# Eight-core recommendation tower: the first x blocks issued by ScalarE, the later x blocks and the parameters paced by other chunks, and the last centring in two instructions

## The chip, the cores and the metric

The kernel runs on all 8 cores of one Trainium2 chip. Each core works on its own 256 of the 2048 rows and reads its own copy of all weights; the cores exchange nothing. The metric is the device time in microseconds (us) of the slowest core. TensorE does the matrix products, ScalarE and VectorE the elementwise work, GpSimd some small vectors and part of the transfers, SyncE most of the transfers.

## The reference

```python
linear_out = x @ linear_w + linear_b
deep_out = silu(x @ deep1_w + deep1_b)
deep_out = silu(deep_out @ deep2_w + deep2_b)
cross_term = x * (x @ cross_w.T) + cross_b
cross_out = cross_term @ proj_w + proj_b
combined = concatenate([linear_out, deep_out, cross_out], axis=-1)      # 2048 x 3072
combined = (combined - bn_mean) * rsqrt(bn_var + 1e-3) * bn_gamma + bn_beta
out = silu(combined @ out_w + out_b)                                    # 2048 x 1024
out = (out - mean(out)) * rsqrt(var(out) + 1e-6) * ln_gamma + ln_beta   # over each row
```

x is 2048 x 1024, every square weight is 1024 x 1024, out_w is 3072 x 1024; all is float32.

## The kernel before, in words

**Precision.** Every factor is held as a high part in TensorE's rounded fp32 format and a low part that carries the rest. ScalarE makes the high part (a copy, L426 for x, L430 and L438 for weights), VectorE the low part (a subtraction, L529 for x, L534 and L542 for weights). A product is three matmuls: high by high and high by low in one of 512 columns (L299), and low by high in one of 256 columns (L304).

**Chunks.** The weights come as 64 chunks of 128 x 1024 (512 KB) through six raw buffers and six split buffers. The first layer (deep1, chunks 0 to 7) is ordered so that work can start early: a pair of chunks 2j and 2j+1 holds the weights for the two x blocks 2j and 2j+1 (the even chunk for output tiles 0 to 3, the odd one for tiles 4 to 7). An x block is 128 x 256 (128 KB); there are eight. So x blocks 2 and 3 are needed from chunk 2 on, blocks 4 and 5 from chunk 4 on, blocks 6 and 7 from chunk 6 on. The chunks 0 to 7 come in 17 pieces (the list LEAD): chunk 0 in pieces of 128, 128 and 256 KB, the rest in halves of 256 KB. Pieces of odd chunks have rows of 1 KB, those of even chunks rows of 2 KB. A half chunk is four steps of TensorE.

**Who loads what.** SyncE issues x block 0, the first two pieces, x block 1, and then the other pieces of the stream in order (L264 and L283). From chunk 6 on each piece waits until the chunk six places before it is split, since it takes its raw buffer. GpSimd issues the x blocks 2 to 7 (L691), two at a time: blocks 2 and 3 when x block 0 is split, 4 and 5 when chunk 0 is split (`split_count(0)` pieces), 6 and 7 when chunk 1 is split (`split_count(1)`). The parameters `prm` (68 KB: biases, batch norm) follow at once (L692). GpSimd then computes scale and shift from them and at L713 waits for TensorE to be through with the eighth chunk counted in `chunk_done`.

**ScalarE's order in the first layer** is that of the pieces, an x block's split ahead of the first piece that needs it. Before that it loads its function table and runs one small activation (L442). Every wait is in program order, so a late x block also holds the weights that stand behind it.

**From chunk 8 on** TensorE runs through the other four layers and the output layer without a program-order change. The end of the kernel is a row mean and variance (L632, L637), the centring (L642: subtract the mean, multiply by ln_gamma), the scaling by rstd with ln_beta added (L651), which GpSimd provides (L721, L722), and the store (L291). For the second 128 rows the output stands in three PSUM pieces of 512, 256 and 256 columns in banks 2, 4 and 5.

Of the kernel before, what the change touches and what calls it, by code (L numbers as in the profile page):

```python
# [17 lines left out]
ROWS, D = 2048, 1024  # L18
# [31 lines left out]
Z_PIECES = ((0, 0, 512, 0), (0, 512, 1024, 1), (1, 0, 512, 2), (1, 512, 768, 4), (1, 768, 1024, 5))  # L50
# [11 lines left out]
X_PIECES = tuple((k, k + 1) for k in range(K))  # L62
# [8 lines left out]
def lead_steps(piece):  # L71

    c, lo, hi = piece
    for at in range(lo, hi, P):
        if c % 2:
            yield 2 * (c // 2) + at // P % 2, WIDE + at // (2 * P)
        else:
            yield 2 * (c // 2) + at // (WIDE * P), at // P % WIDE


def split_count(c):

    return sum(piece[0] <= c for piece in LEAD) + max(c + 1 - K, 0)


def rec_tower(nc, x_t, stream, params, rows, out):
    ctx = ExitStack()
    with ctx:  # L88
        def sb(name, shape, dt=F32):
            return ctx.enter_context(nc.sbuf_tensor(name, shape, dt))  # L90

        def sem(name):
            return ctx.enter_context(nc.semaphore(name))
# [12 lines left out]
        x_raw = sb("x_raw", [P, K, R])  # L106
# [8 lines left out]
        y = sb("y", [P, RT, D])  # L115
        out_bias = sb("out_bias", [P, D])
        ln_gamma = sb("ln_gamma", [P, D])
# [10 lines left out]
        mv = sb("mv", [P, RT, 2])  # L128
        rstd = sb("rstd", [P, RT])
        bank = ctx.enter_context(nc.psum_tensor("bank", [P, 8, N], F32))  # L130

        prm_loaded = sem("prm_loaded")
        x_loaded = [sem(f"x_loaded{i}") for i in range(len(X_PIECES))]
# [9 lines left out]
        w_ready = sem("w_ready")  # L143
# [19 lines left out]
        y_centred = sem("y_centred")  # L163
# [6 lines left out]
        def z_out(piece):  # L170
            r, lo, hi, b = piece
            return bank[:, b, 0:hi - lo]
# [29 lines left out]
        def x_piece_of(k):  # L202
            return next(i for i, (lo, hi) in enumerate(X_PIECES) if lo <= k < hi)

        def lead(tensor, i):

            c, lo, hi = LEAD[i]
            return tensor[:, c % RAW, lo:hi]

        def x_with(i):  # L210

            blocks = {k for k, _ in lead_steps(LEAD[i])} - {k for p in LEAD[:i] for k, _ in lead_steps(p)}
            return sorted({x_piece_of(k) for k in blocks})
# [43 lines left out]

        @block.sync
        def _(sp):
            def load_x(i):  # L260
                lo, hi = X_PIECES[i]
                if lo > 1:
                    return
                sp.dma_start(x_raw[:, lo:hi, :], x_t[lo:hi].rearrange("k p r -> p k r")).then_inc(x_loaded[i], 16)  # L264

            def lead_source(i):

                c, lo, hi = LEAD[i]
                if c % 2:
                    pair = stream[WIDE + lo // (2 * P):WIDE + hi // (2 * P), :, c // 2 * 2 * P:(c // 2 + 1) * 2 * P]  # L270
                    return pair.rearrange("m p n -> p m n")
                return stream[c // 2, :, lo:hi]

            def lead_target(i):

                return lead(w_raw, i).rearrange("p (m n) -> p m n", n=2 * P) if LEAD[i][0] % 2 else lead(w_raw, i)

            for i, (c, _, _) in enumerate(LEAD):
                for piece in x_with(i):
                    load_x(piece)  # L280
                if c >= RAW:
                    sp.wait_ge(w_ready, split_count(c - RAW))
                sp.dma_start(lead_target(i), lead_source(i)).then_inc(lead_loaded[i], 16)  # L283
            for c in range(K, CHUNKS):

                sp.wait_ge(w_ready, split_count(c - RAW))
                sp.dma_start(w_raw[:, c % RAW, :], stream[c]).then_inc(w_loaded[c % RAW], 16)
            for i, (r, lo, hi) in enumerate(STORES):

                sp.wait_ge(y_final, i + 1)  # L290
                sp.dma_start(out[r * P:(r + 1) * P, lo:hi], y[:, r, lo:hi]).then_inc(y_stored, 16)  # L291
            sp.wait_ge(y_stored, 16 * len(STORES))
# [129 lines left out]
        def _(act):  # L422
# [15 lines left out]
                nc.scalar.activation(w_split[:, c % SPLIT, 0, :], w_raw[:, c % RAW, :], ACT.Copy).then_inc(w_hi, 1)  # L438


            act.wait_ge(ones_ready, 1)
            nc.scalar.activation(table_warm[:, :], ones[:, 0:1], ACT.Silu)  # L442
            for i, (c, _, _) in enumerate(LEAD):
                for piece in x_with(i):
                    split_x_hi(piece)
                if c >= SPLIT:
                    wait_chunk_used(act, c - SPLIT)
                split_lead_hi(i)
# [64 lines left out]
            for i, piece in enumerate(Z_PIECES):  # L513
                r, lo, hi, _ = piece
# [10 lines left out]
        def _(dve):  # L525
# [108 lines left out]
            def centre(r):  # L634

                dve.wait_ge(stats_ready, D // Q * (r + 1))
                nc.vector.bn_aggr(mv[:, r, :], stats[:, r, :, :].rearrange("p h s -> p (h s)")).then_inc(mv_ready, 1)  # L637
                dve.wait_ge(mv_ready, r + 1)

                parts = [(z_out(p), p[1], p[2]) for p in Z_PIECES if p[0] == 1] if r else [(y[:, 0, :], 0, D)]  # L640
                for part, lo, hi in parts:
                    nc.vector.scalar_tensor_tensor(out=part, in0=part, scalar=mv[:, r, 0:1], in1=ln_gamma[:, lo:hi],  # L642
                                                   op0=ALU.subtract, op1=ALU.mult).then_inc(y_centred, 1)

            def finish(i):

                r, lo, hi = STORES[i]
                part = z_out(Z_PIECES[i]) if r else y[:, r, lo:hi]
                dve.wait_ge(y_centred, i if r else 1)
                dve.wait_ge(rstd_ready, r + 1)  # L650
                nc.vector.scalar_tensor_tensor(out=y[:, r, lo:hi], in0=part, scalar=rstd[:, r:r + 1],  # L651
                                               in1=ln_beta[:, lo:hi], op0=ALU.mult, op1=ALU.add).then_inc(y_final, 1)
# [19 lines left out]
        @block.gpsimd  # L672
        def _(pool):
            links = [0]

            def link(ins):

                ins.then_inc(pool_chain, 1)
                links[0] += 1
                pool.wait_ge(pool_chain, links[0])  # L680

            for i, (lo, hi) in enumerate(X_PIECES):
                if lo < 2:
                    continue
                if lo == 2:
                    pool.wait_ge(x_ready, 1)
                elif lo % 2 == 0:
                    pool.wait_ge(w_ready, split_count(lo // 2 - 2))  # L690
                pool.dma_start(x_raw[:, lo:hi, :], x_t[lo:hi].rearrange("k p r -> p k r")).then_inc(x_loaded[i], 16)  # L691
            pool.dma_start(prm[:, :], params).then_inc(prm_loaded, 16)  # L692
            link(nc.gpsimd.memset(exps[:, :], -0.5))
            link(nc.gpsimd.memset(bn_eps[:, :], BN_EPS))
            link(nc.gpsimd.memset(ln_eps[:, :], LN_EPS))


            pool.wait_ge(prm_loaded, 16)
            tt = nc.gpsimd.tensor_tensor
            link(tt(scale[:, :], prm[:, VAR:VAR + 3 * K], bn_eps[:, :], ALU.add))  # L700
            link(tt(scale[:, :], scale[:, :], exps[:, :], ALU.pow))
            link(tt(scale[:, :], scale[:, :], prm[:, GAMMA:GAMMA + 3 * K], ALU.mult))
            link(tt(shift[:, 0:K], prm[:, LIN_B:LIN_B + K], prm[:, MEAN:MEAN + K], ALU.subtract))
            link(tt(shift[:, K:2 * K], bn_eps[:, K:2 * K], bn_eps[:, K:2 * K], ALU.subtract))
            link(tt(shift[:, K:2 * K], shift[:, K:2 * K], prm[:, MEAN + K:MEAN + 2 * K], ALU.subtract))
            link(tt(shift[:, 2 * K:3 * K], prm[:, PROJ_B:PROJ_B + K], prm[:, MEAN + 2 * K:MEAN + 3 * K],
                    ALU.subtract))
            link(tt(shift[:, :], shift[:, :], scale[:, :], ALU.mult))
            tt(shift[:, :], shift[:, :], prm[:, BETA:BETA + 3 * K], ALU.add).then_inc(bn_ready, 1)


            pool.wait_ge(chunk_done, K)
            pool.dma_start(out_bias[:, :], rows[2:3, :].to_broadcast([P, D])).then_inc(ln_loaded, 16)  # L713
            pool.dma_start(ln_gamma[:, :], rows[0:1, :].to_broadcast([P, D])).then_inc(ln_loaded, 16)
            pool.dma_start(ln_beta[:, :], rows[1:2, :].to_broadcast([P, D])).then_inc(ln_loaded, 16)
            pool.wait_ge(ln_loaded, 48)

            for r in range(RT):

                pool.wait_ge(mv_ready, r + 1)  # L720
                link(tt(rstd[:, r:r + 1], mv[:, r, 1:2], ln_eps[:, :], ALU.add))  # L721
                tt(rstd[:, r:r + 1], rstd[:, r:r + 1], exps[:, 0:1], ALU.pow).then_inc(rstd_ready, 1)  # L722
# [43 lines left out]
```

## Time and profile before

| | |
|---|---|
| time, median of 3 runs | 194.84 us (194.71 to 194.9) |
| the profiled execution | 195.3 us, span of its slowest core 193.3 us |
| spans of the cores in it | 191.6 to 193.3 us |
| TensorE busy | 184.0 us (95%) |
| VectorE, ScalarE, GpSimd busy | 129.6, 110.8, 16.4 us |
| moved by DMA | 37.47 MB, mean 194 GB/s |
| chain that ended last | PE 85%, DMA 7%, SyncE's queue 4%, DVE 2% |

The engines' busy times overlap, so their sum says nothing of the end. The chain is the line of work, followed back from the last instruction, in which each step released the next; a change that moves no step of that chain moves no time. The span runs from the first to the last instruction of a core; the time of the run is 2.0 us more than the slowest span.

### The profile page before, as it was taken

How to read it: one execution, taken by the hardware profiler on the slowest of the kernel's cores; microseconds unless marked ns; L12 is line 12 of the kernel's file. 1: busy time of each engine (PE TensorE's matmuls, PEld its weight loads, DVE VectorE, ACT ScalarE, POOL GpSimd, SP SyncE). 2: the span in 40 equal slices, each digit the busy share in tenths (PEclk: the TensorE clock that was granted, in tenths of full speed). 3: DMA queues.
4: the chain of work that ended last, by engine and by line, in shares of the span. 5: the costliest groups of instructions: out<-in, count | busy, mean ns of one | idle time of the engine just before them, and what ended most of it. 6: DMA issues, size and time to landing. Idle time of an engine off the chain costs nothing.

```text
span 193.3 us, 2704 instructions; the slowest of 8 cores (191.6 to 193.3 us)
## 1 busy us (share of the span) xinstructions
PE 184.0 (95%) x974; PEld 159.0 (82%) x974; DVE 129.6 (67%) x203; ACT 110.8 (57%) x192; POOL 16.4 (8%) x30
## 2 busy tenths in 40 slices
PE   7799899999999999999999999999999999999960
PEld 7688788888888888888888888888888888888850
DVE  1265589769999787789876777844543455363684
ACT  3365589789997866789567656843344333421120
POOL 0260591210000000000000000000000000000310
PEclk9999999999999999999999999999999999999997
DMA  3999999999977967556887676689765670000023
GB/s 33 301 268 299 322 295 277 314 220 218 336 275 237 241 191 213 147 186 204 213 278 204 191 205 175 182 213 298 216 181 187 199 210 3 0 0 0 3 109 109
DMA packets 13309, 37.47 MB, mean 194 GB/s; under 512 B 1440, under 2 KB 4256, under 8 KB 13296
## 3 DMA queue, kind: packets, MB, share of 16 engines
q1 hardware_dynamic: 12544, 34.87, 61.3%
q0 software_dynamic: 752, 2.43, 5.3%
q8 instruction: 8, 0.13, 0.3%
q14 instruction: 5, 0.04, 0.1%
HBM read 36.25 MB, written 1.05 MB: 193 GB/s over the span
## 4 chain that ended last, share of the span: by engine, by line
PE 85%; DMA 7%; SPq 4%; DVE 2%; issue 1%; ACT 1%; DVEq 0%
PE bank L368 30%; PE bank L372 16%; PE bank L385 11%; PE bank L390 11%; PE bank L387 11%; DMA w_raw<-stream 7%; SPq L283 3%; PE bank L299 3%; PE bank L304 1%; DVE y L651 1%; DVE bank L642 1%; SPq L264 0%; ACT w_split L430 0%; DVE stats L632 0%; DVEq L88 0%
## 5 line engine op out<-in xcount | busy, mean ns | idle before, releaser
L542 DVE TENSOR_TENSOR w_split<-w_raw,w_split 128x1024 fp32r<-128x1024 f32 x56 | 68.5, 1224 | 35.3 <-ACT w_split L438 35.2
L438 ACT ACTIVATE w_split<-w_raw 128x1024 fp32r<-128x1024 f32 x56 | 58.8, 1052 | 28.7 <-PE bank L390 28.0
L368 PE MATMUL bank<-x_split,w_split 128*128 128x512 f32 x128 | 32.0, 392 | 0.0
L368 PEld LDWEIGHTS bank<-x_split,w_split 128*128 128x128 f32 x128 | 23.1, 189 | 4.1
L299 PE MATMUL bank<-x_split,w_split 128*128 128x512 f32 x64 | 19.3, 400 | 1.6 <-ACT w_split L430 1.6
L372 PEld LDWEIGHTS bank<-x_split,w_split 128*128 128x128 f32 x128 | 17.5, 190 | 1.2
L372 PE MATMUL bank<-x_split,w_split 128*128 128x256 f32 x128 | 17.8, 282 | 0.0
L534 DVE TENSOR_TENSOR w_split<-w_raw,w_split 128x512 fp32r<-128x512 f32 (+1 forms) x17 | 11.1, 662 | 7.5 <-ACT w_split L430 7.4
L368 PE MATMUL bank<-h_split,w_split 128*128 128x512 f32 x64 | 16.0, 392 | 0.0
L368 PE MATMUL bank<-cross_split,w_split 128*128 128x512 f32 x64 | 16.0, 392 | 0.0
L464 ACT ACTIVATE lows<-bank,shift,scale 128x256 f32<-128x256 f32 x16 | 9.0, 561 | 10.9 <-PE bank L372 10.9
L430 ACT ACTIVATE w_split<-w_raw 128x512 fp32r<-128x512 f32 (+1 forms) x17 | 10.0, 602 | 7.4 <-DMA w_raw<-stream 7.2
L299 PEld LDWEIGHTS bank<-x_split,w_split 128*128 128x128 f32 x64 | 11.1, 188 | 3.8 <-ACT w_split L430 2.1
L721 POOL TENSOR_TENSOR rstd<-mv,ln_eps 128x1 f32<-128x1 f32 x2 | 1.4, 702 | 146.7 <-DVE mv L637 146.7
L387 PE MATMUL bank<-w_split,h_split 128*128 128x512 f32 (+1 forms) x38 | 13.5, 356 | 0.0
L385 PE MATMUL bank<-w_split,h_split 128*128 128x512 f32 (+1 forms) x38 | 13.5, 356 | 0.0
L368 PEld LDWEIGHTS bank<-h_split,w_split 128*128 128x128 f32 x64 | 11.5, 189 | 2.1
L368 PEld LDWEIGHTS bank<-cross_split,w_split 128*128 128x128 f32 x64 | 11.5, 189 | 2.1
L390 PE MATMUL bank<-w_split,h_split 128*128 128x512 f32 (+1 forms) x38 | 12.9, 355 | 0.0
L387 PE MATMUL bank<-w_split,deep_norm 128*128 128x512 f32 x32 | 12.5, 389 | 0.0
L385 PE MATMUL bank<-w_split,deep_norm 128*128 128x512 f32 x32 | 12.5, 389 | 0.0
L385 PE MATMUL bank<-w_split,proj_norm 128*128 128x512 f32 x32 | 12.4, 389 | 0.0
(75 smaller groups left out, 276.2 us busy)
## 6 DMA issues: line engine op xcount, KB each, us to landing
w_raw<-stream SPq DMA_DIRECT2D x56, 512.0 KB, 4.9
w_raw<-stream SPq DMA_DIRECT2D x15, 256.0 KB, 11.1
x_raw<-x_t POOLq DMA_DIRECT2D x6, 128.0 KB, 7.6
out<-y SPq DMA_DIRECT2D x3, 256.0 KB, 2.3
out_bias<-rows POOLq DMA_DIRECT2D x1, 512.0 KB, 8.4
ln_gamma<-rows POOLq DMA_DIRECT2D x1, 512.0 KB, 10.7
ln_beta<-rows POOLq DMA_DIRECT2D x1, 512.0 KB, 15.0
x_raw<-x_t SPq DMA_DIRECT2D x2, 128.0 KB, 4.5
```

Of the source, the lines that this page charges most:

```text
L283: sp.dma_start(lead_target(i), lead_source(i)).then_inc(lead_loaded[i], 16)
L299: return nc.tensor.matmul(bank[:, b, :], w, act[:, k, :, :].rearrange("p h r -> p (h r)"), start=k == 0, stop=k == K - 1)
L368: nc.tensor.matmul(bank[:, t % BANKS, :], hi[:, k, :], source[layer][:, k, :, :].rearrange("p h r -> p (h r)"), start=k == 0, stop=False)
L372: last = nc.tensor.matmul(bank[:, t % BANKS, 0:R], lo[:, k, :], source[layer][:, k, 0, :], start=False, stop=k == K - 1)
L385: nc.tensor.matmul(z_out(p), hi, w_hi_part[:, p[1]:p[2]], start=q == first, stop=False, skip_group_check=joins)
L387: nc.tensor.matmul(z_out(p), hi, w_lo_part[:, p[1]:p[2]], start=False, stop=False, skip_group_check=joins)
L390: last = nc.tensor.matmul(z_out(p), lo, w_hi_part[:, p[1]:p[2]], start=False, stop=q in stops or p is WHOLE and q == tail - 1, skip_group_ ...
L430: nc.scalar.activation(lead(w_split[:, :, 0, :], i), lead(w_raw, i), ACT.Copy).then_inc(w_hi, 1)
L438: nc.scalar.activation(w_split[:, c % SPLIT, 0, :], w_raw[:, c % RAW, :], ACT.Copy).then_inc(w_hi, 1)
L464: done = nc.scalar.activation(low, part, ACT.Identity, bias=shift[:, at:at + 1], scale=scale[:, at:at + 1])
L534: nc.vector.tensor_tensor(lead(w_split[:, :, 1, :], i), lead(w_raw, i), lead(w_split[:, :, 0, :], i).bitcast(F32), ALU.subtract).then_inc( ...
L542: nc.vector.tensor_tensor(w_split[:, c % SPLIT, 1, :], w_raw[:, c % RAW, :], w_split[:, c % SPLIT, 0, :].bitcast(F32), ALU.subtract).then_ ...
```

## The change

It does four things.

1. x blocks 0 and 1 are issued by ScalarE ahead of its table load, no longer by SyncE. SyncE's first transfer is the first weight piece.
2. GpSimd issues x blocks 6 and 7 when chunk 2 is split instead of chunk 1. Blocks 2 to 5 keep their waits.
3. GpSimd issues the parameters when chunk 4 is split instead of right behind x block 7.
4. The centring of the second 128 rows is two instructions instead of three: the two pieces of 256 columns are taken by one instruction that runs over both banks. What the last stage waits for is counted accordingly.

```diff
@@ SyncE
-            def load_x(i):
-                lo, hi = X_PIECES[i]
-                if lo > 1:
-                    return
-                sp.dma_start(x_raw[:, lo:hi, :], x_t[lo:hi].rearrange("k p r -> p k r")).then_inc(x_loaded[i], 16)
...
             for i, (c, _, _) in enumerate(LEAD):
-                for piece in x_with(i):
-                    load_x(piece)
                 if c >= RAW:
@@ ScalarE
+            for i in (0, 1):
+                lo, hi = X_PIECES[i]
+                act.dma_start(x_raw[:, lo:hi, :], x_t[lo:hi].rearrange("k p r -> p k r")).then_inc(x_loaded[i], 16)
             act.wait_ge(ones_ready, 1)
             nc.scalar.activation(table_warm[:, :], ones[:, 0:1], ACT.Silu)
@@ VectorE
-                parts = [(z_out(p), p[1], p[2]) for p in Z_PIECES if p[0] == 1] if r else [(y[:, 0, :], 0, D)]
-                for part, lo, hi in parts:
+                if r:
+                    (_, lo, hi, _), (_, mid, end, _) = Z_PIECES[2:4]
+                    parts = [(z_out(Z_PIECES[2]), ln_gamma[:, lo:hi]),
+                             (bank[:, Z_PIECES[3][3]:Z_PIECES[3][3] + 2, 0:end - mid],
+                              ln_gamma[:, mid:D].rearrange("p (b n) -> p b n", b=2))]
+                else:
+                    parts = [(y[:, 0, :], ln_gamma[:, :])]
...
-                dve.wait_ge(y_centred, i if r else 1)
+                dve.wait_ge(y_centred, min(i, 3) if r else 1)
@@ GpSimd
+            chunk_split = {4: 0, 6: 2}
             for i, (lo, hi) in enumerate(X_PIECES):
                 if lo < 2:
                     continue
                 if lo == 2:
                     pool.wait_ge(x_ready, 1)
-                elif lo % 2 == 0:
-                    pool.wait_ge(w_ready, split_count(lo // 2 - 2))
+                elif lo in chunk_split:
+                    pool.wait_ge(w_ready, split_count(chunk_split[lo]))
                 pool.dma_start(x_raw[:, lo:hi, :], x_t[lo:hi].rearrange("k p r -> p k r")).then_inc(x_loaded[i], 16)
+            pool.wait_ge(w_ready, split_count(4))
             pool.dma_start(prm[:, :], params).then_inc(prm_loaded, 16)
```

The start of SyncE's program before: two x blocks (x_raw) stand among the weight pieces (w_raw).

```order
L258 UNCONDITIONAL_BRANCH
L264 DMA x_raw<-x_t 128x256
L283 DMA w_raw<-stream 128x256 x2
L264 DMA x_raw<-x_t 128x256
L283 DMA w_raw<-stream 128x512
L283 DMA w_raw<-stream 128x2x256 x2
```

The same place in the changed kernel, with the waits of each row.

```order
L258 UNCONDITIONAL_BRANCH [waits barrier_Pool_Activation_PE_DVE_SP_release]
L275 DMA w_raw<-stream 128x256 x2
L275 DMA w_raw<-stream 128x512
L275 DMA w_raw<-stream 128x2x256 x2
L275 DMA w_raw<-stream 128x512 x2
```

Only weights are left there. The start of ScalarE's program in the changed kernel, where the two x blocks went:

```order
L413 UNCONDITIONAL_BRANCH [waits barrier_Pool_Activation_PE_DVE_SP_release]
L436 DMA x_raw<-x_t 128x256 x2
L438 ACT_TABLE_LOAD
L438 ACTIVATE table_warm<-ones 128x1 [waits ones_ready]
L418 ACTIVATE x_split<-x_raw 128x256 [waits x_loaded0]
L422 ACTIVATE w_split<-w_raw 128x256 [waits lead_loaded0]
```

The two issues stand ahead of the table load; behind it the order is as before. GpSimd's program before, from its first transfer on:

```order
L691 DMA x_raw<-x_t 128x256 [waits x_ready]
L691 DMA x_raw<-x_t 128x256
L691 DMA x_raw<-x_t 128x256 [waits w_ready]
L691 DMA x_raw<-x_t 128x256
L691 DMA x_raw<-x_t 128x256 [waits w_ready]
L691 DMA x_raw<-x_t 128x256
L692 DMA prm<-params 128x136
L693 MEMSET exps 128x24
```

And in the changed kernel:

```order
L695 DMA x_raw<-x_t 128x256 [waits x_ready]
L695 DMA x_raw<-x_t 128x256
L695 DMA x_raw<-x_t 128x256 [waits w_ready]
L695 DMA x_raw<-x_t 128x256
L695 DMA x_raw<-x_t 128x256 [waits w_ready]
L695 DMA x_raw<-x_t 128x256
L697 DMA prm<-params 128x136 [waits w_ready]
L698 MEMSET exps 128x24
```

The order is the same; the parameters have got a wait of their own, and the third pair's wait has another count, which the rows don't show.

## Rows read from the trace of the kernel before

**Rows 1.** Spans of cores: us from first to last instruction, mean granted clock.
```profile
core 3: 193.2 us, clock 0.992
core 4: 193.0 us, clock 0.993
core 7: 193.3 us, clock 0.993
```
**Rows 2.** Chain that ended last, core 7, 5 to 28 us: start, us, what.
```profile
8.21 14.03 DMA w_raw<-stream
22.27 0.64 ACT w_split L430
22.95 1.19 PE bank L299 x4
```
**Rows 3.** The same chain, core 3.
```profile
5.08 8.07 DMA x_raw<-x_t
13.59 0.53 ACT w_split L430
14.19 1.16 PE bank L299 x4
```
**Rows 4.** Timeline of TensorE, cores 7 and 4: start, us, ..., [idle before <-releaser].
```profile
7.83 0.74 PE L299 MATMUL bank<-x_split,w_split 128*128 128x512 f32 x2 [0.98 <-ACT w_split L430]
22.95 1.19 PE L299 MATMUL bank<-x_split,w_split 128*128 128x512 f32 x4 [0.59 <-ACT w_split L430]
25.98 0.40 PE L299 MATMUL bank<-x_split,w_split 128*128 128x512 f32 x1
31.51 0.84 PE L368 MATMUL bank<-x_split,w_split 128*128 128x512 f32 x3
9.59 1.20 PE L299 MATMUL bank<-x_split,w_split 128*128 128x512 f32 x4 [0.73 <-ACT w_split L430]
22.65 1.19 PE L299 MATMUL bank<-x_split,w_split 128*128 128x512 f32 x4 [0.19 <-ACT w_split L430]
```
**Rows 5.** Timeline of SyncE's queue, core 7: first issues.
```profile
0.75 0.37 SPq L264 DMA_DIRECT2D x_raw<-x_t  x1
1.17 0.89 SPq L283 DMA_DIRECT2D w_raw<-stream  x2
2.10 0.43 SPq L264 DMA_DIRECT2D x_raw<-x_t  x1
```
**Rows 6.** Windows, core 7: stretch, us, busy of engines, clock, DMA share, GB/s.
```profile
2.00:3.00 1.00, 1.00 (x7) 1.00 (x6) 0.00 (x0) 0.24 (x2) 0.00 (x0) 1.00 1.09 122
3.00:4.00 1.00, 1.00 (x7) 1.00 (x6) 0.00 (x0) 0.26 (x1) 0.00 (x0) 1.00 0.27 9
4.00:5.00 1.00, 1.00 (x6) 1.00 (x6) 0.42 (x1) 0.16 (x1) 0.08 (x1) 1.00 0.06 22
20.00:22.00 2.00, 2.00 (x14) 1.74 (x13) 0.72 (x2) 0.30 (x1) 0.59 (x2) 1.00 0.96 316
```
**Rows 7.** DMA queues, core 7, 13 to 20.5 us: packets, MB, share of 16 engines.
```profile
q1 hardware_dynamic: 1258, 1.62, 73.4%
q0 software_dynamic: 220, 0.59, 27.0%
```
**Rows 8.** Timeline of GpSimd, core 7.
```profile
10.43 1.06 POOL L691 DMA_DIRECT2D x_raw<-x_t  x2 [4.27 <-DVE w_split L534]
13.10 0.53 POOL L692 DMA_DIRECT2D prm<-params  x1
21.33 0.23 POOL L700 TENSOR_TENSOR scale<-prm,bn_eps 128x24 f32<-128x24 f32 x1 [7.24 <-DMA prm<-params]
```
**Rows 9.** Timeline of ScalarE, core 7.
```profile
3.74 0.42 ACT L426 ACTIVATE x_split<-x_raw 128x256 fp32r<-128x256 f32 x1 [1.49 <-DMA x_raw<-x_t]
17.91 0.42 ACT L426 ACTIVATE x_split<-x_raw 128x256 fp32r<-128x256 f32 x1 [1.07 <-DMA x_raw<-x_t]
23.49 0.40 ACT L426 ACTIVATE x_split<-x_raw 128x256 fp32r<-128x256 f32 x1
29.64 0.51 ACT L486 ACTIVATE vals<-totals,prm 128x256 f32<-128x256 f32 x1 [0.38 <-DVE totals L560]
```
**Rows 10.** Timeline of VectorE, core 7.
```profile
14.38 0.69 DVE L534 TENSOR_TENSOR w_split<-w_raw,w_split 128x512 fp32r<-128x512 f32 x1
20.33 0.69 DVE L534 TENSOR_TENSOR w_split<-w_raw,w_split 128x512 fp32r<-128x512 f32 x1 [0.30 <-ACT w_split L430]
24.56 0.69 DVE L534 TENSOR_TENSOR w_split<-w_raw,w_split 128x512 fp32r<-128x512 f32 x1
```
**Rows 11.** Groups by form, VectorE, core 7, from 187.7 us: xcount | busy us, mean ns.
```profile
L642 DVE SCALAR_TENSOR_TENSOR bank<-bank,mv,ln_gamma 128x256 f32<-128x256 f32 x2 | 0.9, 484 | 0.0
L642 DVE SCALAR_TENSOR_TENSOR bank<-bank,mv,ln_gamma 128x512 f32<-128x512 f32 x1 | 0.8, 759 | 0.0
```

More of the change, by code:

```diff
@@ L638, in centre @@
                 dve.wait_ge(mv_ready, r + 1)
-                parts = [(z_out(p), p[1], p[2]) for p in Z_PIECES if p[0] == 1] if r else [(y[:, 0, :], 0, D)]
-                for part, lo, hi in parts:
-                    nc.vector.scalar_tensor_tensor(out=part, in0=part, scalar=mv[:, r, 0:1], in1=ln_gamma[:, lo:hi],
+                if r:
[5 more added lines that the diff above has]
+                    parts = [(y[:, 0, :], ln_gamma[:, :])]
+                for part, gamma in parts:
+                    nc.vector.scalar_tensor_tensor(out=part, in0=part, scalar=mv[:, r, 0:1], in1=gamma,
                                                    op0=ALU.subtract, op1=ALU.mult).then_inc(y_centred, 1)
```

## The prediction

> **What bounds the kernel now.** I read the spans of the cores first: the slowest three end within 0.3 us of each other [rows 1], so a gain has to reach all of them. Then the chain of waits. Behind the first layer it is TensorE alone: the timeline shows no idle stretch of it after 22.95 us, up to the last products, so what is gained or lost by the end of the first layer is gained or lost at the end. In the first layer the chain differs by core. On core 7 it is a weight transfer issued at 8.21 that lands 14.03 us later, ScalarE's split of it (0.64 us), and then TensorE at 22.95 [rows 2]. By the order of issue this is the first half of chunk 5. TensorE had stood idle 0.59 us for it, and 0.98 us for the very first piece at 7.83 [rows 4]. On core 4 it is the same transfer, with 0.19 us of idle time, and 0.73 us at 9.59, where x block 1 had come late [rows 4]. On core 3 it is x block 2, issued by GpSimd at 5.08 and landed 8.07 us later; TensorE goes on at 14.19 and is not idle again [rows 3]. So three things are late in this kernel's head: the first piece, x block 2, and chunk 5.
>
> Why is chunk 5 late? The transfer engines are full. From 20 to 22 us their mean share is 0.96 at 316 GB/s [rows 6]. From 13 to 20.5 us the queue of GpSimd's transfers (q0, software) moved 0.59 MB beside 1.62 MB of the weight queue [rows 7]. Four x blocks of 0.131 MB and the parameters (0.070 MB) make 0.594 MB, so this is x blocks 4 to 7 and the parameters: all of it ahead of chunk 5, though blocks 6 and 7 are split only from 23.49 on and the parameters are first used at 29.64 [rows 9].
>
> **The change part by part.** All sums are for the profiled execution, 195.3 us with a span of 193.3; the median of the runs is 194.84, and I take differences over to it.
>
> *SyncE's issues.* The first piece was issued at 1.17 behind x block 0, which was issued at 0.75 [rows 5]; it now goes out at 0.75, so 0.42 us earlier. From the third piece on, x block 1's issue (0.43 and a gap of 0.04) is gone too: 0.89 us earlier. The second number is worth nothing by itself, since issues run ahead of the data soon. The first is worth 0.42 us if the transfer starts as much earlier. From 3 to 5 us the engines moved 9 and 22 GB/s with pieces outstanding [rows 6]: something other than bandwidth held them, and I take it to start from the first weight transfer, not from a point in time. Bounds: 0 (it is tied to time) and the 0.98 us idle ahead of the first product on core 7. I take 0.42, the distance of the issues.
>
> *ScalarE's issues.* Two issues at about 0.45 us each put the table load from 0.75 to about 1.65; it took 1.28 us, and the first split only began at 3.74, after 1.49 us of waiting for x block 0 [rows 9]. That wait hides the 0.9 us: cost 0. If x block 0 landed sooner than the table is in (about 3.1), its split would still be over long before the first weight piece is there: cost 0 again. x block 1, issued nearly 1 us earlier, removes most of the 0.73 us on core 4.
>
> The Trainium skill (DMA: Bandwidth & Descriptors, Issuing engines are not separate DMA queues) says that transfers from different engines share the same 16 DMA engines and interleave, so that issuing on two engines saves only issuing time. By that rule the part is worth the 0.42 us and no more, and x block 1 takes its share from the first pieces: 0.131 MB at 316 GB/s is 0.41 us if all of it came first, which would leave about 0.
>
> *x blocks 6 and 7 later.* 0.262 MB leave the stretch ahead of chunk 5, if they start moving late enough. Chunk 2 is split at 14.38 + 0.69 = 15.07 [rows 10]. GpSimd's issue comes some 0.3 us behind, at about 15.4. Block 4 took from 10.43 to 17.91, 7.48 us, to land [rows 8, 9]; block 6 then lands at about 22.9, and does most of its moving in the last half of that, from about 19 on. To be split at 22.27 chunk 5 had to be moved by about 20.3, so I count three quarters of the 0.262 MB as gone, 0.20 MB.
>
> *Parameters later.* Chunk 4 is split at 20.33 + 0.69 = 21.02 [rows 10]: 0.07 MB gone. Together 0.27 MB, at 316 GB/s 0.85 us. With the 0.42 us by which the stream begins earlier, chunk 5 comes 0.85 to 1.27 us earlier. TensorE can use that only as far as it is there itself: it would be idle 0.59 us less and had begun 0.42 us earlier, 1.01 us. Core 7: 1.0 us.
>
> *What that leaves late.* Block 6 at 22.9. Its splits and those of the first half of chunk 6 run from 23.49 to 24.56 + 0.69 = 25.25, 1.76 us [rows 9, 10]: ready at 24.7. TensorE begins chunk 6 just before its product at 25.98 [rows 4], so at about 25.86; 1.0 us earlier is 24.9. Slack 0.2 us: nothing lost at 7.5 us of landing time, 0.5 us lost at 8.2. The parameters took 13.10 to 21.33, 8.2 us [rows 8]; issued at 21.2 they land at 29.4, just when the first activation that reads them wants to run (29.64, or 28.6 when all is 1.0 us earlier). ScalarE may wait 0.8 us there. Behind that activation stand a PSUM read and the split of a chunk beyond chunk 8, and TensorE came to chunk 8 itself only at 31.51 [rows 4]. Cost 0, bounds 0 and 0.8 us. GpSimd's scale and shift are wanted a layer later: cost 0.
>
> *Centring.* A piece of 256 columns takes 484 ns, one of 512 takes 759 ns [rows 11]. Two of the first against one of the second: at most 0.21 us. Consecutive instructions overlap by some 0.1 us, so I take 0.05 us. An access over two banks has no row here; below nothing I allow 0.1 us.
>
> *Core 4 and core 3.* Core 4: 0.19 us at chunk 5, and what the earlier x block 1 and first piece give ahead of it: about 0.5 us. Core 3 gains only what x block 2 gains. From 14.19 on TensorE is never idle, so earlier weights are worth nothing there. GpSimd issues block 2 when block 0 is split, which no part of the change speeds up; but it moves among the weight pieces, which start 0.42 us earlier. Bounds: 0.5 us late to 0.8 us early; I take 0.35 us early, near the 0.42.
>
> *Sum.* The slowest core after the change is then core 3: 193.2 - 0.35 - 0.05 = 192.8 against 193.3, a gain of 0.5 us; with other cores drawing the late x block in other executions I put it at 0.45. 194.84 - 0.45 = 194.4.
>
> **The rivals.**
>
> *A. No change to tell.* The x block 2 lands as before, core 3 stays at 193.2, and only the centring is gained: 194.7. For it: its wait is not touched. Against: cores 4 and 7 gain, and only one core of eight has this chain.
>
> *B. Slower: x block 0 lands late.* Both queues now start at 0.75, so the first weight piece and x block 0 move side by side. On core 7 the engines crept from 3 to 5 us [rows 6], after x block 0 was through. If x block 0 is caught in that, it lands at about 4.7 instead of 3.74, GpSimd issues x block 2 1.0 us later, and core 3's chain is 1.0 us longer: 194.84 + 1.0 - 0.1 = 195.7; with half of it 195.2. It decides from about 0.5 us of delay. For it: the stall is there with no bandwidth used. Against: x block 0 and the first piece were 0.42 us apart before, and block 0 was through in spite of it.
>
> *C. Slower: x block 6 late.* At 8.5 us of landing time it comes at 23.9 and TensorE waits 0.8 us for chunk 6, which takes back most of core 7's gain: 194.8 to 195.0. The Trainium skill (DMA: Bandwidth & Descriptors, Anatomy of one DMA — SWDGE (gpsimd) path) puts a GpSimd transfer at about 2 us and its bytes over 436 GB/s, by which block 6 would land at 17.7 and this rival could not be. The row speaks against that here: 7.48 us [rows 8, 9].
>
> *D. The head shrinks on every core.* The first product comes 0.9 us earlier, x block 2 0.8 us: 193.9 down to 193.7.
>
> **How the numbers follow.** About 0.4 us (0.2%) is what a measurement of this kernel can tell from no change. Forecast 45% with D in it (D alone 12%): faster. A and C near zero: 33%. B and the far end of C: 22%. The likeliest case alone spans 194.1 to 194.6. The range reaches from D, 193.7, to B at half price and a bit, 195.3.
>
> **What would show it.** First transfer of SyncE at 0.75 and the first product of cores like 7 at about 7.4. The idle stretch ahead of chunk 5 gone on all cores, its landing near 21.2. x block 0's split still at about 3.7: if it is at 4.5 or later, B holds. Block 6's split at or after 22.9, with ScalarE waiting for it or not; if TensorE is idle at chunk 6, C. Two L642-like instructions, the second of 2x256 columns in about 0.76 us. It is wrong altogether if the first layer ends no earlier though chunk 5 landed earlier; then x block 2 or another step rules all cores.

## The result, and the profile after

The changed kernel takes 197.36 us (median of 4 runs, 196.48 to 197.88) against 194.87 us for the kernel before; the ratio is 1.0119, with a 95% interval of 1.0095 to 1.0143. It is 1.2% slower; the forecast was 194.4 us, with a range of 193.7 to 195.3. Ratios here and below leave out executions in which the cores of one die ran at a lower granted clock (about 0.85, some 214 us) and those more than 1.5% above the fastest of their kernel, while medians hold them all.

The slowest cores of the profiled execution (197.88 us, the slowest of the four) and two others, by their spans: us from first to last instruction, mean granted clock.

```profile
core 0: 194.1 us, clock 0.995
core 2: 192.1 us, clock 0.990
core 3: 195.8 us, clock 0.984
core 5: 196.1 us, clock 0.984
```

Before, the cores stood within 1.7 us of each other (191.6 to 193.3); now they are 4.0 us apart, and core 2 ends earlier than all but one did before. So in this execution the change helps some cores and harms others. The chain that ended last on core 5, from its start, in order of time (start, us, what):

```profile
0.74 5.73 DMA x_raw<-x_t
6.49 0.42 ACT x_split L418
6.94 0.43 DVE x_split L525
7.68 7.28 DMA x_raw<-x_t
14.98 0.42 ACT x_split L418
15.39 0.53 ACT w_split L422
16.00 2.04 PE bank L291 x4
```

The chain begins with x block 0, issued by ScalarE at 0.74 and landed 5.73 us later; before, its split ran at 3.74 on core 7 [rows 9]. GpSimd sends x block 2 only when block 0 is split, so that left at 7.68 instead of about 5, took 7.28 us as such blocks do there, and TensorE had nothing to do ahead of chunk 2. On four cores (0, 3, 5 and 7) the chain starts in this way, with 4.98 to 5.73 us for block 0. On the other four block 0 was split at 3.6 to 3.7.

TensorE's timeline on core 5 (start, us, what, [idle before <-releaser]):

```profile
7.51 0.70 PE L291 MATMUL bank<-x_split,w_split 128*128 128x512 f32 x2 [0.94 <-ACT w_split L422]
16.00 2.04 PE L291 MATMUL bank<-x_split,w_split 128*128 128x512 f32 x4 [2.51 <-ACT w_split L422]
18.69 1.32 PE L291 MATMUL bank<-x_split,w_split 128*128 128x512 f32 x4
20.33 1.09 PE L291 MATMUL bank<-x_split,w_split 128*128 128x512 f32 x4
21.73 1.09 PE L291 MATMUL bank<-x_split,w_split 128*128 128x512 f32 x4
```

and its windows (stretch, us, busy time of the engines, granted clock, DMA share, GB/s):

```profile
3.00:4.00 1.00, 1.00 (x7) 1.00 (x7) 0.00 (x0) 0.16 (x1) 0.00 (x0) 1.00 0.54 62
14.00:16.00 2.00, 0.00 (x1) 0.03 (x1) 0.48 (x2) 0.94 (x2) 0.00 (x0) 0.94 1.00 340
16.00:17.00 1.00, 1.00 (x3) 0.81 (x4) 0.64 (x1) 0.19 (x1) 0.00 (x0) 0.50 0.99 316
```

The last line's granted clock, the third number from the end, is 0.50: behind 2.51 us of idle time TensorE runs at 1.2 GHz, not 2.4. Four matmuls of 512 columns take 2.04 us there and 1.09 us at full clock. From 16.00 to 20.33 it did two half chunks in 4.33 us; one takes 1.40 us at full clock (20.33 to 21.73), so the lower clock cost 1.53 us on top of the wait. Core 0, the same mechanism without that second loss:

```profile
15.05 1.15 PE L291 MATMUL bank<-x_split,w_split 128*128 128x512 f32 x4 [2.01 <-ACT w_split L422]
```

It stood idle for 2.01 us, kept its clock, and ended at 194.1.

The account for core 5 against core 7 of before: first product 0.32 us earlier (7.51 against 7.83), 1.92 us more idle time at the one late place (2.51 against 0.59), 1.53 us of clock, and 0.13 us less in the centring (below). That is +3.0 us; the spans differ by 2.8. The two rows are of different cores in different executions, so 0.2 us of difference is no finding.

### The profile page after: what moved, and what is told of

The parts are those of the page before. It is cut to its first block, busy times and chain, and to the rows that moved or that the text cites. A ratio compares the mean times of both kernels' runs of the same rounds, so it can differ in the third digit from the quotient of the medians.

```text
span 196.1 us, 2703 instructions; the slowest of 8 cores (192.1 to 196.1 us)
## 1 busy us (share of the span) xinstructions
PE 185.0 (94%) x974; PEld 159.9 (82%) x974; DVE 129.3 (66%) x202; ACT 109.8 (56%) x192; POOL 16.9 (9%) x30
## 4 chain that ended last, share of the span: by engine, by line
PE 88%; DMA 7%; DVE 1%; ACT 1%; issue 1%; DVEq 0%
PE bank L360 30%; PE bank L364 16%; PE bank L379 11%; PE bank L377 11%; PE bank L382 11%; DMA x_raw<-x_t 7%; PE bank L291 6%; PE bank L296 3%; DVE bank L645 0%; DVEq L88 0%; ACT x_split L418 0%; DVE y L654 0%; ACT w_split L422 0%; DVE stats L628 0%; DVE x_split L525 0%
## 5 line engine op out<-in xcount | busy, mean ns | idle before, releaser
L360 PE MATMUL bank<-x_split,w_split 128*128 128x512 f32 x128 | 32.0, 392 | 0.0
L360 PEld LDWEIGHTS bank<-x_split,w_split 128*128 128x128 f32 x128 | 23.1, 189 | 4.1
L291 PE MATMUL bank<-x_split,w_split 128*128 128x512 f32 x64 | 20.3, 419 | 3.4 <-ACT w_split L422 3.4
L364 PEld LDWEIGHTS bank<-x_split,w_split 128*128 128x128 f32 x128 | 17.5, 190 | 1.2
L364 PE MATMUL bank<-x_split,w_split 128*128 128x256 f32 x128 | 17.8, 282 | 0.0
L291 PEld LDWEIGHTS bank<-x_split,w_split 128*128 128x128 f32 x64 | 11.9, 202 | 5.7 <-ACT w_split L422 3.8
L556 DVE TENSOR_TENSOR totals<-bank,lows 128x256 f32<-128x256 f32 x24 | 10.1, 419 | 4.0 <-ACT lows L455 4.0
L296 PE MATMUL bank<-x_split,w_split 128*128 128x256 f32 x64 | 12.5, 289 | 0.0
L379 PE MATMUL bank<-w_split,deep_norm 128*128 128x512 f32 x32 | 12.5, 389 | 0.0
L377 PE MATMUL bank<-w_split,deep_norm 128*128 128x512 f32 x32 | 12.5, 389 | 0.0
```

What stands on the lines that cost most here:

```text
L291: return nc.tensor.matmul(bank[:, b, :], w, act[:, k, :, :].rearrange("p h r -> p (h r)"), start=k == 0, stop=k == K - 1)
L296: return nc.tensor.matmul(bank[:, b, 0:R], w, act[:, k, 0, :], start=False, stop=False)
L360: nc.tensor.matmul(bank[:, t % BANKS, :], hi[:, k, :], source[layer][:, k, :, :].rearrange("p h r -> p (h r)"), start=k == 0, stop=False)
L364: last = nc.tensor.matmul(bank[:, t % BANKS, 0:R], lo[:, k, :], source[layer][:, k, 0, :], start=False, stop=k == K - 1)
L377: nc.tensor.matmul(z_out(p), hi, w_hi_part[:, p[1]:p[2]], start=q == first, stop=False, skip_group_check=joins)
L379: nc.tensor.matmul(z_out(p), hi, w_lo_part[:, p[1]:p[2]], start=False, stop=False, skip_group_check=joins)
```

## The experiments

Ratios are to the kernel before, run beside each version on the same chip.

**Part 1 undone.** The changed kernel with x blocks 0 and 1 back on SyncE.

```diff
@@ SyncE
+                for piece in x_with(i):
+                    load_x(piece)
@@ ScalarE
-            for i in (0, 1):
-                ...
-                act.dma_start(x_raw[:, lo:hi, :], ...)
```

> The changed kernel with part 1 undone: x blocks 0 and 1 are issued by SyncE as before; parts 2 to 4 stay. Theory 1 (x block 0, issued at the same moment as the first weight piece, is caught in the slow start of the weight transfers on about half the cores, and x block 2 waits for it): x block 0 is split at 3.2 to 3.9 on every core again, x block 2 lands at 10.8 to 13.2, and the time is 194.0 to 194.8. Theory 2 (a second hardware queue harms whatever it carries): the same here. Theory 3 (the later x blocks 6 and 7 or parameters are what costs): 196.5 to 197.5, as in the changed kernel.

Measured: 0.9967 (0.9949 to 0.9985), 194.82 us against 195.24. Block 0 is split at 2.9 to 3.8 on all cores. The DMA queues of core 7 from 13 to 20.5 us (packets, MB, share of 16 engines):

```profile
q1 hardware_dynamic: 1451, 1.90, 76.9%
q0 software_dynamic: 175, 0.50, 21.0%
```

The weight queue moved 1.90 MB in that stretch instead of 1.62, GpSimd's 0.50 instead of 0.59 [rows 7]. Both together moved 2.40 MB instead of 2.21, so most of the added weights is not room that GpSimd's transfers left. Core 7 issued blocks 6 and 7 at 14.47. On core 3, which issued them at 15.61, GpSimd's queue moved half of the 0.59 MB of before:

```profile
q0 software_dynamic: 106, 0.30, 13.1%
```

On four of the eight cores TensorE has no idle stretch behind 10 us, and on none is it idle ahead of chunk 5. Parts 2 to 4 together are a gain in most executions, and theory 3 falls. Two of the twelve took 197.90 and 198.03 us, one core ending 3 us behind most others with a mean granted clock of 0.985 or 0.981, so undoing part 1 does not rule such a core out.

**Part 1 alone.** The kernel before with ScalarE's two issues.

```diff
@@ SyncE
-                for piece in x_with(i):
-                    load_x(piece)
@@ ScalarE
+            for i in (0, 1):
+                lo, hi = X_PIECES[i]
+                act.dma_start(x_raw[:, lo:hi, :], x_t[lo:hi].rearrange("k p r -> p k r")).then_inc(x_loaded[i], 16)
```

> The kernel before with part 1 alone: ScalarE issues x blocks 0 and 1 ahead of its table load. Theories 1 and 2: 196.5 to 197.6, with x block 0 split at 5.7 to 6.5 on about half the cores, x block 2 landing at 13.6 to 15.8 there, TensorE idle for about 2 us ahead of chunk 2 and a lower granted clock behind that. Theory 3: 194.5 to 195.

Measured: 1.0122 (1.0080 to 1.0163, three executions), the whole loss. The chain on core 4, which ended at 196.0, and TensorE's row there:

```profile
0.74 5.93 DMA x_raw<-x_t
...
7.88 6.88 DMA x_raw<-x_t
```

```profile
15.80 2.04 PE L291 MATMUL bank<-x_split,w_split 128*128 128x512 f32 x4 [2.25 <-ACT w_split L422]
```

Four cores (0, 3, 4 and 6) have block 0 split at 5.5 to 7.3, and three of them have a mean granted clock of 0.983 or 0.984, the others 0.990 or more. It is a different set of cores from the changed kernel's, so it is no property of a core.

**GpSimd's wait taken off.** x blocks 2 and 3 no longer wait for block 0.

```diff
-                    pool.wait_ge(x_ready, 1)
+                    pool.wait_ge(ones_ready, 1)
```

> The changed kernel, but GpSimd issues x blocks 2 and 3 at once (its wait is on the first small memset, not on the split of x block 0). Theory 1: x block 0 still lands at 5.7 to 6.5 on about half the cores, but x block 2 lands at 9 to 11 on all of them, TensorE is not idle for more than 0.5 us ahead of chunk 2, and the time falls from 197.4 to 194.0 to 195.0. If what costs is something else that x block 0's lateness only goes along with, it stays at 196.5 or more.

Measured: 1.0036 (1.0015 to 1.0056), so two thirds of the loss is gone by that edit. Block 0 still comes late on three cores (split at 6.15 to 6.9). No core waits for block 2 any more: it is split at 10.8 to 12.5, behind weights that had come later. That is the other side of it. ScalarE on core 0:

```profile
9.64 1.31 ACT L422 ACTIVATE w_split<-w_raw 128x512 fp32r<-128x512 f32 x2 [4.68 <-DMA w_raw<-stream]
```

A quarter of a megabyte of x is now issued ahead of the third weight piece (GpSimd's at 1.31 us, the piece at 1.64), and TensorE is idle up to 3 us near 9 us instead of near 14. On core 0, the slowest at 194.8 us, block 0 was in time (split at 3.62) and the third weight piece took 7.98 us to land, so what is left of the loss has another cause there than a late block 0. The time was put at 194.0 to 195.0; it was 196.0. The path through block 2 is shown; the forecast of at most 0.5 us of idle time ahead of chunk 2 held, but idle time came back ahead of earlier pieces.

**One queue, weights first.** Is it the second hardware queue or the order? SyncE issues everything, each x block behind the weight piece that it stood ahead of.

```diff
             for i, (c, _, _) in enumerate(LEAD):
-                for piece in x_with(i):
-                    load_x(piece)
                 if c >= RAW:
                     sp.wait_ge(w_ready, split_count(c - RAW))
                 sp.dma_start(lead_target(i), lead_source(i)).then_inc(lead_loaded[i], 16)
+                for piece in x_with(i):
+                    load_x(piece)
```

> The kernel before, SyncE issues everything, but each x block behind the piece it stood ahead of: first weight piece, x block 0, second and third piece, x block 1. Theory 1a (the first weight transfers have a slow start on about half the cores, and whatever is issued after or with them is caught in it): x block 0 is split at 5.5 to 7 on about half the cores, though only one hardware queue is used, and the time is 196 to 198. Theory 1b (it takes two queues starting at once): x block 0 is split at 3.6 to 4.2 on all cores, 0.4 us later than before, and the time is 194.8 to 195.6.

Measured: 1.0100 (1.0073 to 1.0128, two executions). With a single queue block 0 is split at 4.85 to 6.20 on five cores, on three of them earlier than the 5.5 that theory 1a gave, and at 3.84 to 3.86 on the other three. Core 6, ScalarE:

```profile
5.92 0.42 ACT L426 ACTIVATE x_split<-x_raw 128x256 fp32r<-128x256 f32 x1 [3.69 <-DMA x_raw<-x_t]
```

So two queues are not needed for it: it is enough that a weight piece is issued before block 0. Theory 1b falls as the only cause. Block 1 stood one place later here too, and ScalarE waits for it on all cores, which is part of the time.

**A lead of 0.3 us.** The changed kernel, only SyncE's first issue waits for VectorE's first memset.

```diff
@@ SyncE
+            sp.wait_ge(ones_ready, 1)
             for i, (c, _, _) in enumerate(LEAD):
```

> The changed kernel, but SyncE's first issue waits for the first small memset, so it goes out at about 1.05 instead of 0.75, 0.3 us behind x block 0 on ScalarE's queue. Theory 1a with a lead of 0.3 us being enough: x block 0 is split at 3.2 to 4.1 on all cores, 194.0 to 194.8. If 0.3 us is not enough, or if theory 1b holds and the two queues disturb each other anyway: x block 0 still at 5.5 or later on some cores, 195.5 to 197.4.

Measured: 0.9952 (0.9935 to 0.9970), 194.49 us against 195.53: faster than before, and with the two queues of the changed kernel. SyncE's and ScalarE's first rows on core 3:

```profile
1.03 3.63 SPq L276 DMA_DIRECT2D w_raw<-stream  x7
...
3.17 0.42 ACT L419 ACTIVATE x_split<-x_raw 128x256 fp32r<-128x256 f32 x1
6.86 0.42 ACT L423 ACTIVATE w_split<-w_raw 128x256 fp32r<-128x256 f32 x1 [3.27 <-DMA w_raw<-stream]
```

Two queues by themselves do no harm, so theory 2 falls. Block 0's split no longer waits at all; it starts when ScalarE is through with its table, at 3.04 to 3.18 on all eight cores. The weights' slow start is still there (3.27 us of waiting, then the first piece). All cores end between 191.0 and 192.7. One wait of 0.3 us turns a loss of 1.2% into a gain of 0.5%. How much of that gain part 1 brings is not resolved, as parts 2 to 4 alone had 0.33% and the intervals overlap.

**Only block 1 on ScalarE.** SyncE issues block 0 first, then only weights.

```diff
@@ SyncE (the changed kernel)
+                for piece in x_with(i):
+                    load_x(piece)          # block 0 only
@@ ScalarE
-            for i in (0, 1):
+            for i in (1,):
```

> The changed kernel, but SyncE issues x block 0 ahead of the first weight piece, as before, and ScalarE issues only x block 1. Theory 1: x block 0 is through before the weights start, split at 3.2 to 3.9; x block 1 may be late on some cores but nothing of GpSimd's waits for it; 193.8 to 194.7. Theory 2: x block 1 on the second queue disturbs the first pieces as well; 195.5 to 197.5.

Measured: 1.0007 (0.9970 to 1.0044). Block 0 is split at 3.3 to 4.2, on three cores later than the 3.9 of theory 1, and the time misses theory 1's 193.8 to 194.7. The executions fall into two groups, six at 194.4 to 195.1 and five at 196.4 to 197.4; their median, 195.76, stands in theory 2's range and describes neither. In the profiled one (196.38) core 2 ended last, at 194.6:

```profile
11.53 1.20 PE L299 MATMUL bank<-x_split,w_split 128*128 128x512 f32 x4 [2.04 <-ACT w_split L430]
```

What it waited for was its fourth weight piece, not an x block, 8.24 us from issue to landing, and its granted clock fell to 0.50 behind that wait. On core 5 the 1.17 us ahead of chunk 2 were for x block 2, which took 8.45 us from issue to landing. Which transfer is struck in this head differs from core to core. A block 0 that is split by 4.2 us does not make the head safe: weight pieces and block 2 still come late by 0.2 to 2 us.

**Both x blocks ahead of all weights, on SyncE** (with parts 2 to 4).

```diff
@@ SyncE
+            for i in (0, 1):
+                load_x(i)
             for i, (c, _, _) in enumerate(LEAD):
-                for piece in x_with(i):
-                    load_x(piece)
```

> Parts 2 to 4 of the change, SyncE issues x blocks 0 and 1 ahead of all weights, one queue. Theory 1a: both x blocks are split by 3.2 to 4.5 (block 1 behind the first two weight pieces in program order, so when they are), no core waits for block 1; the first weight pieces are issued 0.4 us later and the first product comes at 6.1 to 8.3; 194.2 to 195.2. Theory 1b: the same. If the slow start strikes the second transfer of a queue whatever it is, x block 1 is as late as the weights were and the time is 195 or more.

Measured: 1.0020 (0.9988 to 1.0052), about 195.9 us where 194.2 to 195.2 was expected: no gain, although parts 2 to 4 are in it. Block 0 is split by 3.74 everywhere, and no core waits for block 1. What is late is the first weight piece: on core 0

```profile
7.70 0.74 PE L299 MATMUL bank<-x_split,w_split 128*128 128x512 f32 x2 [1.83 <-ACT w_split L430]
```

and on six of the eight cores the first product waited 1.3 us or more, on core 2 even 5.14 us. These rows are of an execution of 198.63 us, one of its slower ones, and the times scatter (194.79 to 197.34 among those in the ratio). So no more is read from it than that no gain from a safer block 0 shows here.

**Parts 3 and 4 alone.** As part 1 undone, but x blocks 6 and 7 on the split of chunk 1.

```diff
-            chunk_split = {4: 0, 6: 2}
+            chunk_split = {4: 0, 6: 1}
```

> Parts 3 and 4 of the change without parts 1 and 2: x blocks 6 and 7 are issued when chunk 1 is split, as before, the parameters when chunk 4 is split. If the 0.3% by which parts 2 to 4 together gained came mostly from the 0.26 MB of x blocks 6 and 7 moved behind chunk 5, this is 0.1% or less faster than before (194.9 to 195.2 where before is 195.2); if from the parameters and the centring (0.13 us by its rows), it is within 0.1% of the run with parts 2 to 4, 194.5 to 194.8.

Measured: 0.9976 (0.9958 to 0.9994) against 0.9967 (0.9949 to 0.9985) with part 2. The intervals overlap nearly whole. That the x blocks 6 and 7 carry most of the gain is not borne out: in this trace too no core's TensorE is idle ahead of chunk 5, though GpSimd's queue still moved 0.50 to 0.52 MB from 13 to 20.5 us, only the parameters less than before. How the gain is shared between parts 2, 3 and 4 stays open.

**Part 1 alone, with the lead.** The run of part 1 alone plus the wait on the memset.

```diff
@@ SyncE (the run of part 1 alone)
+            sp.wait_ge(ones_ready, 1)
             for i, (c, _, _) in enumerate(LEAD):
```

> The kernel before with part 1 alone, and SyncE's first issue waiting for the first small memset (0.3 us behind x block 0). Parts 2 to 4 are left out. If the theory holds (part 1 is good once x block 0 has a lead), it is 0 to 0.3% faster than before; with parts 2 to 4 it was 0.48% faster, and parts 2 to 4 alone 0.33%, so 0.15% is the middle. If the lead is what parts 2 or 3 need to be safe, it is slower than before.

Measured: 0.9981 (0.9962 to 1.0000), the interval ending at 1, where the same kernel without the wait had 1.0122. Block 0 is split at 3.04 to 3.37 on all cores. TensorE on core 3:

```profile
22.21 1.19 PE L292 MATMUL bank<-x_split,w_split 128*128 128x512 f32 x4 [0.40 <-ACT w_split L423]
```

The wait ahead of chunk 5 is back here on two cores, as parts 2 and 3 are left out: the same place as in the kernel before [rows 2, 4].

**x block 2 on the landing of block 0.** The version with the lead, and GpSimd waits for the transfer, not for both splits.

```diff
@@ GpSimd (the version with the lead)
-                    pool.wait_ge(x_ready, 1)
+                    pool.wait_ge(x_loaded[0], 16)
```

> The changed kernel with SyncE's first issue waiting for the first small memset, and GpSimd issuing x blocks 2 and 3 when x block 0 has landed, not when it is split, so about 0.8 us earlier. If x block 2 is what holds TensorE ahead of chunk 2, as on core 3 of the kernel before, it lands at 10.0 to 11.5 and the time is 194.0 to 194.4 where before is 195.2. If blocks 2 and 3 ahead of the first weight pieces take bandwidth from these, the first products come later and the time is 194.6 to 195.2.

Measured: 194.32 us median against 195.09 for the kernel before; ratio 0.9977 (0.9946 to 1.0008), an interval too wide to rank it against the version with the lead. Two of its twelve executions took 196.8 us. Block 2 is split at 9.4 to 10.8 us, against 10.3 to 11.7 with the lead alone. The profiled execution is the fastest of the twelve, 193.88 us, with spans of 191.0 to 192.1:

```profile
core 1: 192.1 us, clock 0.995
core 2: 191.0 us, clock 0.989
core 3: 192.0 us, clock 0.995
```

The best version with an interval clear of 1 is the changed kernel with the lead of 0.3 us (0.9952).

## Why the prediction was wrong, point by point

**What bounds the kernel: right.** The head, TensorE behind it, and three late things: first piece, x block 2, chunk 5. With chunk 5 no longer late, x block 2 decided.

**The step that failed** is the one on ScalarE's issues, with "cost 0": I asked what the later table load would cost ScalarE and what block 1 would take from the first pieces, and not what the first weight piece, issued at the same moment, would do to block 0, in the sum. It stood there as rival B, at 22% with the far end of C, and with its term mis-sized. B put block 0's split at about 4.7, its cost at 1.0 us and the time at 195.7. Measured: split at 5.74 to 6.49 on four cores, 2.0 to 2.75 us later than 3.74, and behind it a step that B did not have, the clock: 1.53 us on core 5, and on core 3 as well. In the sum the step is core 3's term for x block 2, 0.35 us early with 0.5 us late as its far bound: block 2 was issued 2.5 us later there (7.60 against 5.08), and was split at 14.64 instead of 13.17. The argument against B, that block 0 and the first piece were 0.42 us apart and block 0 was through, was read the wrong way round. It said that 0.42 us was enough; the change took it away. A lead of 0.29 us (0.74 to 1.03) is enough, as the run with the wait on the memset shows; 0.01 us is not.

**SyncE's issues: right in direction.** The first weights go out at 0.75, and on the four cores where block 0 came late the first product ran at 6.96 to 7.51; before, on the four slowest to start, it ran at 7.18 to 7.85. That fits the 0.42 us that were taken but does not measure them, as ScalarE now came to the first piece only behind block 0 (6.82 behind 6.49 on core 5). It was worth nothing there, since block 2 decided later.

**The table load: right.** Table and first activation are over at 3.16 on core 5, and ScalarE waited 3.3 us behind them. The Trainium skill (DMA: Bandwidth & Descriptors, Issuing engines are not separate DMA queues) says that transfers interleave on the same 16 DMA engines whichever engine issued them, and that issuing on several saves only issuing time. The runs agree as far as they go: block 0 behind or beside a weight piece is late with one queue as with two. That the order of the first issues can move block 0 by 2.0 to 2.75 us is these runs' number.

**Chunk 5: the wait is gone, the working behind it is borne out only in part.** ScalarE splits it without waiting in the changed kernel on core 5, and with part 1 undone no core's TensorE waits for it. The sum had 0.27 MB of GpSimd's transfers leave the stretch ahead of chunk 5. With part 1 undone, from 13 to 20.5 us, these moved 0.29 MB less on core 3, where chunk 2 was split about as late as the sum assumed, and 0.09 MB less on core 7, where it was split 1 us earlier. And with the parameters alone moved, 0.07 MB, the wait ahead of chunk 5 was gone as well. What it gained in time with parts 2 to 4 is 0.33% (0.15 to 0.51), 0.3 to 1.0 us, over all parts; 1.0 was forecast for core 7 and 0.45 for the slowest.

**Block 6 late (rival C): ScalarE's wait came, its price didn't.** ScalarE on core 5:

```profile
24.19 0.42 ACT L418 ACTIVATE x_split<-x_raw 128x256 fp32r<-128x256 f32 x1 [2.70 <-DMA x_raw<-x_t]
```

It waited 2.70 us for block 6, issued at 18.77 and so landed after 5.4 us, not 7.48; TensorE has no idle stretch there, as it was behind itself. With part 1 undone and with the lead, ScalarE waits for block 6 on most cores, and TensorE still does not stand idle for it.

**Parameters: right.** On core 5 issued at 21.84, in use by GpSimd at 29.07; the first activation that reads them ran at 31.93 without waiting.

**Centring: right in sign, low in size.** VectorE's last instructions, two rows of core 7 before and two of core 5 after:

```profile
187.79 1.54 DVE L642 SCALAR_TENSOR_TENSOR bank<-bank,mv,ln_gamma 128x512 f32<-128x512 f32 x3
189.24 1.53 DVE L651 SCALAR_TENSOR_TENSOR y<-bank,rstd,ln_beta 128x512 f32<-128x512 f32 x3
190.68 1.42 DVE L645 SCALAR_TENSOR_TENSOR bank<-bank,mv,ln_gamma 128x512 f32<-128x512 f32 x2
192.00 1.52 DVE L654 SCALAR_TENSOR_TENSOR y<-bank,rstd,ln_beta 128x512 f32<-128x512 f32 x3
```

From the first centring to the first scaling 1.32 us; before it was 1.45 us. So 0.13 us, where 0.05 was taken and 0.21 was the bound [rows 11]. The access over two banks costs no more than one within a bank (754 ns mean for the two).

**x block 2's own landing time** was taken 0.35 us earlier. From issue to landing it was 7.28 us on core 5 and 7.02 on core 3, against 8.07 on core 3 before [rows 3]; the issue, 2.6 us later, is what counted.

## What to carry to other kernels

At the start of a kernel, the order of the first transfers is a dependency, even across queues: let the small block that others wait for go out first, with a real lead, before freeing another queue to start at once. When two issues become simultaneous, ask of each what the other's start does to it, and follow who waits for its split; here one wait of 0.3 us on an engine that had nothing else to do made the difference between 1.2% slower and 0.5% faster. A wait of TensorE of nearly 2 us or more has to be priced with the clock that may follow it: of the idle stretches of 1.8 to 3.0 us in the first layer, over all traces, the clock fell behind nine and stayed behind five.

## What the runs showed of the hardware

The weights' first transfers have a slow start on two to six of the cores, and not the same ones in each run: 62 GB/s from 3 to 4 us on core 5 with 7 transfers issued. In the kernel before, cores 0, 3, 4 and 7 moved 9 to 52 GB/s in that stretch, the others 125 to 138. In the traces of the kernel before, the changed kernel, part 1 alone with and without the lead, and the changed kernel with the lead, the four slow cores are one each of the neighbours 0 and 1, 2 and 3, 4 and 5, 6 and 7. That neighbours compete for something would fit, but is not shown; with both x blocks first, six cores were slow. An x block issued together with them or behind them is caught in it (landing after 4.78 to 6.51 us with two queues at one time), with one queue split at 4.85 to 6.20 us on five cores; one issued 0.29 us ahead is not. What the slow start is (an address, a queue or the memory) was not tried and stays open.

TensorE's clock fell to 0.50 behind 2.51 us (core 5) and 2.38 us (core 3) without work and stayed at 1.00 on core 0 behind 2.01 us; the fall cost 1.5 us beside the wait. In the run of part 1 alone it fell on core 3 behind 1.91 us as well, at the very start, where the small warm-up products had been all its work (windows of that core):

```profile
6.00:8.00 2.00, 0.38 (x4) 0.19 (x2) 0.28 (x1) 0.73 (x3) 0.00 (x0) 1.00 1.06 307
9.00:10.00 1.00, 1.00 (x5) 0.84 (x4) 0.87 (x3) 0.88 (x2) 0.71 (x2) 0.50 0.95 310
```

And in the run with one queue and weights first, core 6 stood idle for 2.54 us and kept its clock (its row, and its window behind it):

```profile
15.45 1.17 PE L299 MATMUL bank<-x_split,w_split 128*128 128x512 f32 x4 [2.54 <-ACT w_split L430]
16.00:17.00 1.00, 1.00 (x8) 0.91 (x7) 1.00 (x4) 1.00 (x3) 0.00 (x0) 1.00 1.02 267
```

In the same run core 2 lost it behind 1.84 us. So the length of the idle stretch alone does not tell whether the clock falls.

GpSimd's transfers of 128 KB took 5.4 us from issue to landing when issued at 18.77, and 7.3 us at 7.68; the two differ in the traffic around them, and whether that is the cause was not tried.
